# First ring piece in eight transfers of 16 rows, one of them ahead of the other loads

### What does this kernel compute?

```python
# idx: (512, n) int32 of 0 and 1; W: (n, 64) float32
# n: decade 12, movie 7500, category 32, person 12500, company 2500
decades = _norm_rows(d @ W_dec, sum(d, axis=1))
movies = m @ W_mov
decades = _norm_rows(decades, sum(m, axis=1))      # by the movie sums, a second time
categories = _norm_rows(c @ W_cat, sum(c, axis=1))
persons = _norm_rows(p @ W_per, sum(p, axis=1))
companies = _norm_rows(q @ W_com, sum(q, axis=1))
return concatenate([decades, movies, categories, persons, companies], axis=1)
```

### Which lines change?

The first piece (16 chunks, 36,864 bytes on each of 128 partitions) is loaded in eight transfers. Transfer k takes partitions k, k+8, k+16 and so on, 16 rows. Transfer 0 is issued ahead of `first` and `short`, the others behind them, and the piece counts as landed when all eight have ended.

```diff
+EIGHT = 8
         def _(sp):
+            def columns(i):
+                at = PIECES[i].first % RING_CHUNKS * CHUNK
+                return slice(at, at + PIECES[i].n * CHUNK)
+
+            def load_by_eight(k):
+
+                sp.dma_start(ring[k:P:EIGHT].rearrange("p r c -> p (r c)")[:, columns(0)], x_pieces[0][k:P:EIGHT]
+                             ).then_inc(loaded[0], 16)
+
+            load_by_eight(0)
             sp.dma_start(first[:], x_first).then_inc(first_loaded, 16)
             sp.dma_start(short[:], x_short).then_inc(short_loaded, 16)
 
             def forward(i):
 
-                sp.wait_ge(loaded[i], 16)
+                sp.wait_ge(loaded[i], 16 * EIGHT if i == 0 else 16)
                 sp.sem_inc(landed, PIECES[i].n)
...
-                at = p.first % RING_CHUNKS * CHUNK
-                sp.dma_start(ring[:].rearrange("p r c -> p (r c)")[:, at:at + p.n * CHUNK], x_pieces[i]
-                             ).then_inc(loaded[i], 16)
+                if i == 0:
+                    for k in range(1, EIGHT):
+                        load_by_eight(k)
+                else:
+                    sp.dma_start(ring[:].rearrange("p r c -> p (r c)")[:, columns(i)], x_pieces[i]
+                                 ).then_inc(loaded[i], 16)
```

### What did one profiled run look like?

The page is one execution under the profiler, slowest core; times in us unless marked ns, Lnnn a source line. Parts: engine busy times, 40 slices in busy tenths (PEclk is TensorE's granted clock), DMA queues, the critical chain, the costliest instruction groups (busy, mean ns, idle before and its releaser), DMA issues.

```text
span 128.8 us, 8299 instructions
## 1 busy us (share of the span) xinstructions
PE 97.4 (76%) x2793; PEld 94.3 (73%) x2793; DVE 61.7 (48%) x191; ACT 63.9 (50%) x179; POOL 59.5 (46%) x188
## 2 busy tenths in 40 slices
PE   1019919973996996993795469799799969799990
PEld 0019819973996995992785469699798969699980
DVE  0010073644353674661663466366565746466642
ACT  3070023746363774660665427467576646466650
POOL 3000023635354674660672427467466656466640
PEclk9999995999589999999999999999999999999999
DMA  3989889899899899898898998999999999999964
GB/s 102 500 366 538 378 366 549 366 389 526 366 446 469 366 526 389 366 538 378 366 549 366 423 492 366 481 437 400 399 458 423 412 418 418 421 423 408 406 230 138
DMA packets 3632, 52.70 MB, mean 409 GB/s; under 512 B 416, under 2 KB 1056, under 8 KB 1840
## 3 DMA queue, kind: packets, MB, share of 16 engines
q1 hardware_dynamic: 3632, 52.70, 96.4%
HBM read 52.04 MB, written 0.66 MB: 409 GB/s over the span
## 4 chain that ended last, share of the span: by engine, by line
DMA 57%; PE 31%; issue 3%; DVE 2%; ACT 2%; POOL 1%; ACTq 1%; SPq 0%; POOLq 0%; DVEq 0%
DMA ring<-x_piece 52%; PE main_ps L319 26%; PE extra_ps L311 5%; DMA first<-x_first 4%; POOL weights L209 1%; ACT held L236 1%; ACT main_ps L238 1%; ACT short_floats L218 0%; DVE inverses L257 0%; DVE reciprocal L256 0%; DVE main_ps L284 0%; DVE decade_mean L289 0%; DVE result_category L262 0%; DVE result_person L262 0%; DVE floats L270 0%
## 5 line engine op out<-in xcount | busy, mean ns | idle before, releaser
L319 PE MATMUL main_ps<-weights,floats 128*64 128x65 f32 x2736 | 89.6, 228 | 19.8 <-POOL weights L209 11.5
L319 PEld LDWEIGHTS main_ps<-weights,floats 128*64 128x64 f32 x2736 | 87.1, 142 | 22.4 <-POOL weights L209 13.0
L209 POOL COPY weights<-ring 128x64 f32 x171 | 58.3, 344 | 64.3 <-SPq L156 32.6
L225 ACT CAST floats<-ring 128x192 f32 x171 | 58.4, 351 | 55.4 <-SPq L156 26.2
L270 DVE CAST floats<-ring 128x320 f32 x171 | 56.5, 340 | 48.2 <-PE main_ps L319 21.7
L311 PE MATMUL extra_ps<-first_weights,first_floats 128*128 128x65 f32 (+2 forms) x32 | 5.7, 349 | 7.5 <-ACT short_floats L218 7.5
L311 PEld LDWEIGHTS extra_ps<-first_weights,first_floats 128*128 128x128 f32 x32 | 5.6, 237 | 7.8 <-issue 7.8
L284 DVE COPY main_ps<-extra_ps 128x260 f32<-128x260 f32 x1 | 0.4, 437 | 8.8 <-PE extra_ps L311 8.8
L216 ACT CAST first_floats<-first 128x2048 f32<-128x2048 int32 x1 | 1.9, 1898 | 4.5 <-DMA first<-x_first 4.5
L275 DVE COPY first_weights<-first 128x512 f32<-128x512 f32 x1 | 0.4, 429 | 6.5 <-DMA first<-x_first 6.5
L216 ACT ACT_TABLE_LOAD x1 | 1.3, 1283 | 0.7 <-PEq L397 0.7
(11 more groups left out here) (30 smaller groups left out, 6.3 us busy)
## 6 DMA issues: line engine op xcount, KB each, us to landing
ring<-x_piece SPq DMA_DIRECT2D x7, 4608.0 KB, 22.3
ring<-x_piece SPq DMA_DIRECT2D x1, 3744.0 KB, 21.6
ring<-x_piece SPq DMA_DIRECT2D x1, 2880.0 KB, 20.4
ring<-x_piece SPq DMA_DIRECT2D x1, 2592.0 KB, 22.1
ring<-x_piece SPq DMA_DIRECT2D x1, 2304.0 KB, 22.4
ring<-x_piece SPq DMA_DIRECT2D x1, 1728.0 KB, 23.6
first<-x_first SPq DMA_DIRECT2D x1, 1280.0 KB, 5.8
ring<-x_piece SPq DMA_DIRECT2D x1, 1152.0 KB, 23.6
```

Source lines behind the costliest of these rows:

```text
L209: nc.gpsimd.tensor_copy(slot_weights[:, s, 0:FACTORS], ring[:, r % RING_ROUNDS, s * CHUNK:s * CHUNK + FACTORS].bitcast(F32)).then_inc(read ...
L225: nc.scalar.copy(slot_floats[s][:, BY_DVE:BATCH], ring[:, r % RING_ROUNDS, s * CHUNK + FACTORS + BY_DVE:(s + 1) * CHUNK]).then_inc(ready[s ...
L319: last = nc.tensor.matmul(main_ps[h:h + FACTORS, j, :], idx[:, j * P + h:j * P + h + FACTORS], w, start=False, stop=False, skip_group_chec ...
```

### How long did it take before?

| What | Before |
| --- | --- |
| Time, median of 3 (lowest to highest) | 132.03 us (130.92 to 132.28) |
| Profiled execution: its own time, its span | 132.01 us, 128.8 us |
| TensorE busy | 97.4 us (76%) |
| VectorE, ScalarE, GpSimd busy | 61.7, 63.9, 59.5 us |
| Moved by DMA | 52.70 MB, mean 409 GB/s, 96.4% of 16 engines' span |
| DMA packets | 3632, of which 416 under 512 B |
| Chain that ended last | DMA 57%, TensorE 31%, issue 3% |

### What was expected?

The prediction took the DMA engines to bound the kernel; a gain of 0.7 us at the start less 0.2 us for more transfers gave 0.5 us at best, likeliest 0.4 us: 131.6 us, range 130.7 to 132.4 us.

### Faster or slower?

Slower: a run takes 9.0% more time than it did.

The changed kernel takes 143.58 us (median of 3; 143.23 to 143.95) against 132.03 us before. The ratio is 1.0899, 95% interval 1.0849 to 1.095: 11.5 us slower.

What follows compares the result with a forecast made beforehand.

Steps and rivals of the forecast that it cites:

- the DMA engines bound the kernel: From 3 us on the DMA engines are busy without a gap, at 429 GB/s with large pieces; the last lands at 122.4 us.
- the price of the seven more transfers: Seven more transfers, each with 16 small closing packets, were said to cost 0.2 us, at most 0.56 us.
- the row of 36,864 bytes at the full rate: In the new leading transfer, one such row per engine, 0.59 MB in all, takes 1.4 us at 429 GB/s.
- The gain at the start: Up to 3 us, the leading transfer fills half-busy engines: 0.29 MB more, or 0.7 us; about 0.3 us if latency remains.
- was said to land 1 us later: At the start, `first` lands about 1 us later and TensorE starts as much later, which shouldn't reach the end.
- The prediction's way to a slower end: Closing packets cost 0.56 us, the slow start remains, TensorE's 1 us delay reaches the end: 133.6 us; over 1% slower, chance 0.06.
- the queue of loads is deep enough to cover a later start of TensorE: In the chain of pieces, the queue holds some 9 us of work, so TensorE makes up its 1 us delay.

### Why was the prediction wrong?

The kernel became 11.5 us slower (143.58 against 132.03 us) because transfers that write only every eighth partition, 16 rows each, load at half the rate: 203 GB/s while the first piece loads (10 to 27.4 us) instead of 429, with the engines busy all the time. The prediction was 131.6 us, with chances of 0.06 for slower.

- That the DMA engines bound the kernel was right, and it is why the loss shows in full: from 31 to 61 us both kernels move 433 GB/s, so nothing is made up. Each engine has eight rows of the piece, 36,864 bytes each. The first took 2.53 us, and the six that begin from 10 to 27.4 us took 2.85 us each, instead of 1.37: 1.16 + 6 x 1.48 = 10.0 us of the 11.5. The second begins among the rows of the other loads; if it took as much too long (1.2 to 1.5 us, an estimate from the others), the eight rows are 11.2 to 11.5 us, the whole loss.
- The step that failed is the price of the seven more transfers. They were priced by their closing packets alone, the small writes that announce the end of a transfer (0.2 us, 0.56 us at most), and the row of 36,864 bytes at the full rate, 1.4 us at 429 GB/s. That rate was measured on transfers of all 128 partitions, and the prediction carried it over to one of 16 partitions without asking where the 16 rows land. With the eight transfers cut by columns, so that each takes all partitions, the kernel took 132.38 us (ratio 1.0042, interval 0.9999 to 1.0086): neither their number nor the closing packets cost much. With 16 neighbouring partitions in each it took 161.25 us, at 114 to 118 GB/s. So the rate depends on which partitions a transfer writes: against all 128 it fell by a factor of two for every eighth one and nearly four for 16 neighbours.
- That it is the destination was shown by changing the rest. With the source in one block for each transfer, writing every eighth partition still took 143.9 us; with source rows 294,912 bytes apart, writing 16 neighbours still took 161.77 us; with eight packets instead of one between closing packets, every eighth partition took 144.31 us.
- Of why, the Trainium skill, "SBUF — State Buffer", section "Door 1: The DMA port swizzle", says that 16 ports lead into SBUF, and that bits 2 to 4 and bit 6 of the partition number choose the port, so that four neighbours share one. By that rule every eighth partition reaches 8 ports and 16 neighbours 4, a half and a quarter of the rate; the trace agrees with 203 and 118 of 429 GB/s. It agrees in a second place: with the fifth transfer the partitions become those that by this rule lie on the other eight ports, and its rows, which begin while some of the fourth still run, took 2.67 us against 2.86 and 2.87 of the fourth and the sixth. With the source in blocks it was 2.76 against 2.89 and 2.87 us. No run here shows a port itself, and none wrote 16 partitions that by this rule reach all 16 ports, so it is not shown that transfers of 16 rows can load at the full rate.
- The gain at the start (0.3 to 0.7 us) failed too. The low rate at the start, 72 GB/s from 1 to 2 us and 184 from 2 to 3, was to be filled by the transfer put ahead. With the column cut, one transfer of all partitions ahead, the packets began in the same slice of 1.6 us, the rates were 60 and 161 GB/s, and there was no gain. With all eight transfers of every eighth partition behind the other loads the kernel took 143.6 us, the same as with one ahead. Rows of 36,864 bytes put ahead at the full rate were not run.
- The load `first`, whose chunks are multiplied first, was said to land 1 us later; ScalarE begins on it 3.6 us later, at 10.16 instead of 6.53 us. With all eight transfers behind it, it was there at 6.51 us, and the kernel still took 143.6 us, so this delay cost nothing that shows.
- The prediction's way to a slower end was put at 133.6 us (all closing packets at 0.56 us, and 1 us of late start) and contained none of the real cause. The question that was missing is the rate of the new transfer, not its overhead.

That the queue of loads is deep enough to cover a later start of TensorE was not put to the test: the first piece came later still. In the stretches where TensorE had nothing to do its granted clock was lower too (a mean of 0.81 from 10 to 30 us, against 0.91 before; 0.50, the level of 1.2 GHz, from 25 to 30 us, when TensorE had been idle since 19.4 us), but the transfers set the pace there, and the end followed their delay.

### What carries over to other kernels?

A rate belongs to a shape: before a transfer is split by partitions, ask which partitions its rows hit at one time, and take the rate from a transfer that writes the same ones. A load that has to be cut is better cut along the free dimension (the bytes within a partition), with all 128 partitions in each part; that had no sure cost here (ratio 1.0042, interval 0.9999 to 1.0086), where cuts by partition cost 9% (143.58 against 132.03 us) and 22% (161.25 against 131.94 us). In a profile such a loss does not show in the busy share but in GB/s at full share, or in the time of one row.

### What did the runs show of the hardware?

- Sixteen rows on every eighth partition were loaded at 203 GB/s (10 to 27.4 us of the change), sixteen neighbours at 114 to 118 (20 to 40 us), all 128 at 413 in eight transfers cut by columns (8.3 to 16.7 us) and at 429 in whole pieces, always from HBM and with 16 engines at work.
- The layout of the source did not matter at these reduced rates: rows one after another and rows 294,912 bytes apart gave 143.9 and 143.58 us when every eighth partition was written, 161.25 and 161.77 us with neighbours.
- SyncE took 0.58 us to issue the first transfer of every eighth partition and 0.38 us for that of all partitions, and the first packets began in the slices of 2.0 and 1.6 us. The change from 0 to 8 us, in slices of 0.2 us (busy share of the DMA engines in tenths, then GB/s):

```profile
DMA  0000000000999660000022099616949797979898
GB/s 0 0 0 0 0 0 0 0 0 0 1290 922 369 184 184 0 0 0 0 0 51 51 0 205 359 154 51 205 461 154 512 307 512 307 563 307 512 358 512 358
```
